# The causal mask written into the scores' PSUM banks by ScalarE instead of by TensorE, and the key's zeros made at its copy

## What was changed

ScalarE copies the mask (`mask_f`, 128 x 256, repeated four times) over both banks of the scores once per tile, after the value copies and ahead of its half of `probsT`; the score products add onto what stands there (`start=False`, as before). The four mask products of each tile are gone; once, ahead of the loop, two products with `start=True` open the banks. VectorE writes the rotated query and key with one addition into `slots`, now 512 columns, without gaps; TensorE transposes four blocks, and ScalarE's copy out of PSUM makes the two keys with zeros by scaling the key's 256 columns with a per-row factor of one or zero, twice. The transposed blocks no longer reach into the bank of the value rows, and their wait for the value copies is gone.

```diff
--- before.py
+++ after.py
@@ -35,7 +35,7 @@
 EXPERTS, FF = 8, 512
 ROUND = 12582912.0
 MASKED = -1.0e30
-CONSTANTS = 6
+CONSTANTS = 7
 EPS = 1e-5
 
 
@@ -168,8 +168,8 @@
         tokb = sb("tokb", [P, DIM])
         rope_c = sb("rope_c", [P, 2 * DIM])
         rope_s = sb("rope_s", [P, 2 * DIM])
-        mask = sb("mask", [P, DIM], BF16)
         mask_f = sb("mask_f", [P, DIM])
+        k_rows = sb("k_rows", [P, 2])
         wmax = sb("wmax", [P, 2])
         wall = sb("wall", [P, 2])
         winv = sb("winv", [P, 2])
@@ -181,7 +181,7 @@
         rot_a = sb("rot_a", [P, 2 * DIM])
         rot_b = sb("rot_b", [P, 2 * DIM])
 
-        slots = sb("slots", [P, 3 * DIM])
+        slots = sb("slots", [P, 2 * DIM])
 
         qkT = sb("qkT", [P, 6, P])
         vpair = [[sb(f"vpair{par}{b}", [P, PAIRS, 2 * VW]) for b in range(2)] for par in range(2)]
@@ -202,7 +202,7 @@
         ps_s = ps_sc[:, :].rearrange("p (bank half n) -> p bank half n", bank=2, half=2)
         ps_p = ps("ps_p", [P, 4, DIM])
         ps_qk, ps_v = ps_p[:, 0:2, :], ps_p[:, 2:4, 0:P]
-        ps_qkT = ps_p[:, 0:3, :].rearrange("p a b -> p (a b)")
+        ps_qkT = ps_p[:, 0:2, :].rearrange("p a b -> p (a b)")
         ps_o = ps("ps_o", [P, HEADS0 * VW])
 
         consts_in, weights_in = sem("consts_in"), sem("weights_in")
@@ -216,7 +216,7 @@
         qk_done, v_done = sem("qk_done"), sem("v_done")
         rot_parts, rotated, v_ready = sem("rot_parts"), sem("rotated"), sem("v_ready")
         qkT_done, qkT_ready = sem("qkT_done"), sem("qkT_ready")
-        half_scores = sem("half_scores")
+        half_scores, opened, seeded = sem("half_scores"), sem("opened"), sem("seeded")
         scores_done, shift_ready, probs_ready = sem("scores_done"), sem("shift_ready"), sem("probs_ready")
         pT_done, pT_a_ready, pT_b_ready, pv_done = (
             sem("pT_done"), sem("pT_a_ready"), sem("pT_b_ready"), sem("pv_done"))
@@ -265,14 +265,19 @@
             @block.scalar
             def _(act):
                 for dst, name in ((ident, "ident"), (posb, "pos"), (tokb, "tok_b"), (rope_c, "rope_c"),
-                                  (rope_s, "rope_s"), (mask_f, "mask0")):
+                                  (rope_s, "rope_s"), (mask_f, "mask0"), (k_rows, "k_rows")):
                     act.dma_start(dst[:, :], A[name]).then_inc(consts_in, 16)
                 act.wait_ge(weights_in, 48)
                 for name in ("wp", "wqkv", "wo"):
                     nc.scalar.copy(parts[name][0][:, :], whole[name][:, :]).then_inc(w_hi, 1)
                 act.wait_ge(consts_in, 16 * CONSTANTS)
-                nc.scalar.copy(mask[:, :], mask_f[:, :])
                 nc.scalar.copy(ident_bf[:, :], ident[:, :]).then_inc(w_hi, 1)
+
+                def seed(t):
+
+                    wait(act, shift_ready, 2 * t)
+                    nc.scalar.copy(ps_sc[:, :].rearrange("p (j n) -> p j n", n=DIM),
+                                   mask_f[:, :].unsqueeze(1).to_broadcast([P, 4, DIM])).then_inc(seeded, 1)
 
                 def normalise(t):
 
@@ -308,6 +313,8 @@
                                 ins = nc.scalar.copy(vpair[par][b][q, :, half * VW:half * VW + DK0],
                                                      ps_v[q, b, :].rearrange("p (pr d) -> p pr d", d=DK0))
                         ins.then_inc(v_ready, 1)
+                    if on(t, N):
+                        seed(t)
                     if on(t - 1, N):
                         wait(act, pT_done, t)
                         wait(act, pv_done, t - 1)
@@ -316,9 +323,14 @@
                     if on(t, N):
                         wait(act, qkT_done, t + 1)
                         wait(act, scores_done, t)
-                        nc.scalar.copy(qkT[:, :, :].rearrange("p a b -> p (a b)"),
-                                       ps_qkT).then_inc(qkT_ready, 1)
-
+                        nc.scalar.copy(qkT[:, 0:2, :].rearrange("p a b -> p (a b)"), ps_qkT[:, 0:DIM])
+
+                        for v in range(2):
+                            ins = nc.scalar.activation(qkT[:, 2 + 2 * v:4 + 2 * v, :].rearrange("p a b -> p (a b)"),
+                                                       ps_qkT[:, DIM:2 * DIM], ACT.Copy, scale=k_rows[:, v:v + 1])
+                        ins.then_inc(qkT_ready, 1)
+
+                act.wait_ge(opened, 1)
                 in_pairs(act, body, N)
                 for t in range(N, N + 3):
                     body(t, t % 2, 0)
@@ -328,8 +340,8 @@
                 nc.gpsimd.memset(neg_half[:, :], -0.5)
                 for tile in range(2):
                     for b in range(2):
-                        nc.gpsimd.memset(vpair[tile][b][:, :, :], 0.0)
-                nc.gpsimd.memset(slots[:, :], 0.0).then_inc(setup_pool, 1)
+                        ins = nc.gpsimd.memset(vpair[tile][b][:, :, :], 0.0)
+                ins.then_inc(setup_pool, 1)
                 pool.wait_ge(setup_pool, 1)
                 n = 1
                 for tile in range(2):
@@ -482,13 +494,7 @@
                                                 ALU.mult).then_inc(rot_parts, 1)
                         wait(dve, rot_parts, t + 1)
                         wait(dve, qkT_done, t)
-                        nc.vector.tensor_tensor(slots[:, 0:DIM], rot_a[:, 0:DIM], rot_b[:, 0:DIM], ALU.add)
-
-                        spread = slots[:, DIM:].rearrange("p (v pair w d) -> p v pair w d", v=2, w=2, d=DK0)
-                        ka, kb = (r[:, DIM:].rearrange("p (pair v d) -> p v pair d", v=2, d=DK0) for r in (rot_a, rot_b))
-                        for v in range(2):
-                            ins = nc.vector.tensor_tensor(spread[:, v, :, v, :], ka[:, v, :, :], kb[:, v, :, :], ALU.add)
-                        ins.then_inc(rotated, 1)
+                        nc.vector.tensor_tensor(slots[:, :], rot_a[:, :], rot_b[:, :], ALU.add).then_inc(rotated, 1)
                     if on(t - 2, N):
 
                         wait_apart(dve, res_ready, t - 1)
@@ -553,9 +559,6 @@
 
                 def scores(half):
 
-                    for bank in range(2):
-                        nc.tensor.matmul(ps_s[:, bank, half, :], ident_bf[:, :], mask[:, :], start=True, stop=False,
-                                         skip_group_check=True)
                     for cc in range(2):
                         for bank in range(2):
                             j = 2 * bank + half
@@ -572,7 +575,8 @@
                 def body(t, par, _):
                     if on(t - 1, N):
                         wait(pe, qkT_ready, t)
-                        wait(pe, shift_ready, 2 * t - 2)
+                        wait(pe, seeded, t)
+                        pe.nop(nofuse=True)
                         scores(0).then_inc(half_scores, 1)
                     if on(t - 2, N):
                         wait(pe, att_ready, 2 * t - 2)
@@ -614,8 +619,7 @@
                         transposes(ps_t, probs, PAIRS).then_inc(pT_done, 1)
                     if on(t, N):
                         wait(pe, rotated, t + 1)
-                        wait(pe, v_ready, t + 1)
-                        transposes(ps_qkT, slots, 6).then_inc(qkT_done, 1)
+                        transposes(ps_qkT, slots, 4).then_inc(qkT_done, 1)
                     if on(t - 1, N):
                         wait(pe, pT_a_ready, t)
                         wait(pe, pT_b_ready, t)
@@ -632,6 +636,10 @@
                 embed(0)
                 pe.wait_ge(consts_in, 16 * CONSTANTS)
                 pe.wait_ge(w_hi, 4)
+                for bank in range(2):
+                    ins = nc.tensor.matmul(ps_sc[:, bank * 512:(bank + 1) * 512], ident_bf[:, :],
+                                           parts["wqkv"][0][:, 0:512], start=True, stop=True)
+                ins.then_inc(opened, 1)
                 pe.wait_ge(w_lo, 3)
                 pe.wait_ge(setup_pool, 9)
                 in_pairs(pe, body, N)
@@ -1987,6 +1995,7 @@
         "rank": np.tile(EXPERTS - np.arange(EXPERTS, dtype=np.float32)[None], (P, 1)),
         "tnum": np.tile(np.arange(2 * TILES, dtype=np.float32)[None], (P, 1)),
         "mask0": np.tile(causal, (2, 4)),
+        "k_rows": (np.arange(P)[:, None] % SLOT // DK0 == np.arange(2)[None]).astype(np.float32),
         "fold": np.concatenate([np.tile(np.eye(64), (1, TOK)), np.tile(causal1, (1, TOK))], 1).astype(np.float32),
     }
 
```

## What the kernel has to compute

```python
q = proj(wq); k = proj(wk); v = proj(wv)          # (B, 16, 64, 16) each
q = _rope(q, cos, sin)
k = _rope(k, cos, sin)
scores = jnp.einsum('bhnd,bhmd->bhnm', q, k) / jnp.sqrt(jnp.asarray(dk, x.dtype))
causal = jnp.tril(jnp.ones((T, T), dtype=bool))
scores = jnp.where(causal[None, None], scores, -jnp.inf)
attn = jax.nn.softmax(scores, axis=-1)
head = jnp.einsum('bhnm,bhmd->bhnd', attn, v)
concat = head.transpose(0, 2, 1, 3).reshape(B, T, D)
return jnp.einsum('btd,ed->bte', concat, wo)
```

## Baseline

| | before |
|---|---|
| time, median of three runs | 1628.39 us |
| the profiled execution: its time / its span | 1630.63 / 1628.8 us |
| TensorE products, busy | 1344.4 us (83%) |
| VectorE, busy | 1080.2 us (66%) |
| ScalarE, busy | 777.5 us (48%) |
| GpSimd, busy | 550.0 us (34%) |
| 32 row maxima of the scores, first and last start | 33.5 and 376.3 us |
| TensorE products busy, 280 to 375 us | 90.69 of 95 us, granted clock 1.00 |

### Profiler output for the unedited kernel

How to read it: one execution, slowest core, us unless ns; L and a number is a source line. 1 busy time by engine, 2 the same in 40 slices (tenths; PEclk the granted TensorE clock), 3 DMA queues, 4 the chain that set the end, 5 groups by cost and what they waited for, 6 DMA issues and landing times. The chain is left out here.

```text
span 1628.8 us, 42288 instructions
## 1 busy us (share of the span) xinstructions
PE 1344.4 (83%) x14879; PEld 1006.6 (62%) x14903; DVE 1080.2 (66%) x2201; ACT 777.5 (48%) x1455; POOL 550.0 (34%) x707
## 2 busy tenths in 40 slices
PE   5799999994856589998989898999850399999566
PEld 3577777773233378787878787888740244444344
DVE  3677777774878677766667676777649544444477
ACT  2244444442843355544545454555423266666354
POOL 3223333320646412222222221222117466666223
PEclk9899999996865599999999999999865599999899
DMA  6010100000000430000000000000014333333564
GB/s 279 2 78 0 77 0 0 0 1 0 1 1 0 142 74 9 12 5 12 5 12 8 9 8 9 8 9 8 9 55 153 142 125 134 129 135 129 187 211 151
DMA packets 34984, 94.83 MB, mean 58 GB/s; under 512 B 5296, under 2 KB 14640, under 8 KB 33712
## 3 DMA queue, kind: packets, MB, share of 16 engines
q1 hardware_dynamic: 24496, 63.10, 11.8%
q0 software_dynamic: 9216, 28.32, 5.0%
q10 hardware_dynamic: 1152, 1.64, 0.3%
HBM read 65.78 MB, written 27.26 MB: 57 GB/s over the span
## 5 line engine op out<-in xcount | busy, mean ns | idle before, releaser
L1103 POOL TENSOR_TENSOR normed<-probs,inv 128x512 f32<-128x512 f32 x64 | 66.7, 1042 | 506.6 <-DVE inv L1191 506.6
L78 PE MATMUL ps_p<-h1T_hi,wqkv_hi 128*128 128x256 bf16 x768 | 214.9, 280 | 7.8 <-DVE h1T_lo L1136 5.5
L79 PE MATMUL ps_p<-h1T_lo,wqkv_hi 128*128 128x256 bf16 x768 | 213.7, 278 | 0.0
L80 PE MATMUL ps_p<-h1T_hi,wqkv_lo 128*128 128x256 bf16 x768 | 213.3, 278 | 0.0
L1023 ACT COPY qkv<-ps_p 64x512 f32<-64x512 f32 x192 | 110.8, 577 | 182.6 <-PE ps_p L80 182.2
L1206 DVE TENSOR_TENSOR oT_lo<-ps_o,oT_hi 64x256 bf16<-64x256 f32 x256 | 108.0, 422 | 82.2 <-ACT oT_hi L1068 79.6
L1145 DVE COPY qkv<-ps_p 64x512 f32<-64x512 f32 x192 | 131.8, 688 | 14.4 <-PE ps_p L80 9.9
L1706 ACT COPY ps_eu<-bias_e 128x1024 f32 x72 | 73.1, 1017 | 92.8 <-DVE g L1743 81.0
L1782 PE MATMUL ps_eu<-we_hi,xT_hi 128*128 x288 | 110.8, 385 | 5.2 <-issue 2.1
L1068 ACT CAST oT_hi<-ps_o 64x256 bf16<-64x256 f32 x256 | 93.9, 367 | 34.5 <-PE ps_o L1312 32.3
L1782 PE MATMUL ps_eu<-we_hi,xT_lo 128*128 x286 | 109.4, 383 | 0.8
(11 more groups left out here) (281 smaller groups left out, 3730.6 us busy)
## 6 DMA issues: line engine op xcount, KB each, us to landing
pair_g<-gated_rows SPq DMA_DIRECT2D x32, 512.0 KB, 4.0
patches<-patches_in SPq DMA_DIRECT2D x3, 3072.0 KB, 9.8
stage_we<-we_in SPq DMA_DIRECT2D x16, 512.0 KB, 4.1
qkv<-fold_in SPq DMA_DIRECT2D x2, 2048.0 KB, 17.5
h_rows<-h SPq DMA_DIRECT2D x32, 128.0 KB, 1.7
bias_e<-be_in SPq DMA_DIRECT2D x1, 4096.0 KB, 14.8
tower_out<-c_final SPq DMA_DIRECT2D x32, 128.0 KB, 3.3
patches<-patches_in SPq DMA_DIRECT2D x1, 2304.0 KB, 7.9
```

The costliest lines, as they stand in the source:

```text
L78: nc.tensor.matmul(out, sh, mh, start=first and k == 0, stop=False)
L79: nc.tensor.matmul(out, sh, ml, start=False, stop=False)
L80: ins = nc.tensor.matmul(out, sl, mh, start=False, stop=last and k == n - 1)
```

## A guess before measuring

The first stage's ring around TensorE, 10.40 us per tile, was taken to set the time. 28 turns x 0.89 = 25 us, plus about 1 for the rest, on 1628.4 gave 1654 us, with 1643 to 1661 for 8 in 10.

## Timing with the edit

Change in run time: +0.87%.

The changed kernel takes 1641.74 us (median of four runs, 1640.5 to 1645.15) against 1627.95 us (median of four): a ratio of 1.0087, 95% interval 1.0069 to 1.0104, so 13.8 us slower. The predicted time was 1654 us, with 1643 to 1661 as its range. The profiled execution of after took 1640.5 us with a span of 1638.7 us; that of before had a span of 1628.8 us.

| stretch, first to last start | before | after | difference |
|---|---|---|---|
| span's start to the first row maximum | 33.5 us | 30.7 us | -2.8 |
| first to last row maximum (first stage) | 342.8 us | 376.1 us | +33.3 |
| last row maximum to the first `oT_lo` (MLP between) | 220.7 us | 221.1 us | +0.4 |
| first to last `oT_lo` (second attention, not touched) | 606.0 us | 585.2 us | -20.8 |
| last `oT_lo` to the end | 425.8 us | 425.6 us | -0.2 |

What follows compares the result with a forecast made beforehand.

Steps and rivals of the forecast that it cites:

- the ring of waits that sets the turn: First stage, once per tile around TensorE: value products, attention rows, projections, value copies, probsT copies; one turn 10.40 us.
- The copy's own term: ScalarE's mask copy between value copies and its half of probsT: +0.89 us per turn, 25 us over 28 turns.
- The copy on the ring: First stage: ScalarE's mask copy, taken as 1.017 us, delays its half of probsT and the value products, +0.89 us per turn.
- The forecast start of the products: Value products in a steady first-stage tile: at about 311.40 us instead of 310.51.
- Mask products and transposes put at nothing: First stage: removing four mask products and two of six transposes counted as no gain on the ring.
- the forecast's argument: Ahead of the first stage's value products TensorE is idle, which speaks against its own work setting the turn (near 1597 us).
- The other stages counted as unchanged: Whole kernel: only first-stage turns were priced, 25 us plus about 1 for the rest; no term for the second attention.

## Afterwards

### Why the prediction was wrong in size

The prediction said: slower, 1654 us, because ScalarE's copy of the mask into the scores' banks stands ahead of its half of `probsT`, on the ring of waits that sets the turn, and because the TensorE work taken out is not on that ring. The kernel got slower, by 13.8 us (1.0087, interval 1.0069 to 1.0104), half of the forecast. The main cause of the loss is the one named: with the same change but the copy placed ahead of the value copies, where ScalarE had been waiting for 1.26 us, the kernel took 1602.2 us, and the kernel before with only such a copy added at the change's place took 1650.5 us, 22 us more than before. The step that failed is that only the first stage's turn was priced: the second attention, counted as unchanged, gained 21 us, while a fall of TensorE's clock in the first stage, which was in no term, cost about 13 us. The copy's own term was also too large.

- **The copy on the ring: right mechanism, mis-sized.** It was put at 0.89 us in each of 28 turns, 25 us. At full clock the turn grew by 0.65 us (10.40 and 10.57 us became 11.05 and 11.21), 18 us over the last 27 turns; the first four grew by 3 us together. The forecast start of the products was 0.25 us too late for two reasons: ScalarE begins the mask copy 0.10 us before its last value copy has ended (309.78 against 309.88 us), and TensorE follows 0.05 us after ScalarE's copy, where the forecast had taken over the 0.19 us that lay between VectorE's copy and the products before.
- **Mask products and transposes put at nothing: true of this kernel, but for a reason that was misread.** From the value products to the attention split it took 2.89 us before and 2.90 us after, with the four products gone. But the forecast's argument, that TensorE stood idle ahead of the value products, does not fit the trace of before: TensorE had no idle time there, as its six transposes of `slots` ran up to the products (309.73 to 310.57 us, the products at 310.51). So by the trace the 0.19 us were no delay of TensorE's start; it was still busy. With the copy out of the way the whole change brought the turn down by 0.21 us (10.19 and 10.34 us): VectorE's half of `probsT` starts 1.02 us after the first value copy instead of 1.15, since VectorE's additions into `slots` take 0.61 us instead of 0.74 up to the start of its next instruction, and TensorE, its four transposes already done, follows the end of both halves after 0.10 us. The changed kernel gets none of this, because there ScalarE's half ends last. So moving the copy out of the way shortened the full-clock turn by 0.86 us and not by 0.65; adding such a copy to the kernel before lengthened it by 0.80 us.
- **TensorE's clock: not in the sum, about 13 us.** Ten turns took 12.4 us, because the granted clock fell to half for part of each (0.50 to 0.53 over three microseconds); from 100 to 350 us it was 0.94 on average, before 1.00. What preceded it was one unbroken idle stretch of TensorE, 1.24 us ahead of the value products. The copy makes some 0.7 us of it, the shorter and earlier transposes the rest: with the copy alone added to the kernel before, the idle time was split into 0.26 and 0.73 us and the clock stayed full; with the transposes put back late in the changed kernel (0.26 and 0.58 us) one slow turn was left of ten. Putting the mask products back beside the rest did not help (clock 0.93), though it brought TensorE's idle time in a turn down to that of the kernel with the late transposes (1.24 to 1.40 us against 1.25 to 1.45). So the saving on the transposes made the loss larger. More work of TensorE in the gap ahead of the value products kept the clock at 0.99, more work at the scores did not (0.93); by what rule the clock falls, no run shows.
- **The other stages counted as unchanged: wrong, by 21 us.** The forecast counted the first stage alone. The second attention, whose code did not change, takes 585.2 instead of 606.0 us. Before, at the five places where the loop had gone back to its start, TensorE ran one product of the scores (at 690.21, 769.45, 849.64, 928.89 and 1007.72 us), stood for 2.36 to 2.79 us under "issue", and ran the other 31 in 1.97 us, in one of the five in 1.42 us, with a granted clock of 0.50 over two microseconds or more. After, at the same five places (721.04, 796.50, 871.77, 946.98 and 1022.49 us), the 32 products run in one piece of 1.15 us; the "issue" waits at the scores were 16.3 us in seven, and are 3.8 us in two, both ahead of the first product. The cause is where the loop stands in TensorE's stream of instructions, by a count of the program 89 places earlier since the first stage has fewer. That the place is the cause is shown both ways: 89 idle instructions put back into the changed kernel made the stage 606.8 us and the kernel 1664.2 us; 167 added to the kernel before, with nothing of the change, made the stage 587.2 us and the kernel 1612.9 us. Packets of the instruction queue in the stage went with it, 77 in the slow place and 72 in the quick one: five more, as many as there are such turns, and in each of the five waits of before one packet arrived. 167 places later does nearly the same as 89 earlier (587.2 and 585.2 us); the runs do not show why, nor at which other places in the stream the loop would have such waits.

The sum that was measured: 18 (copy on the ring, 27 turns) + 3 (the first four turns) + 13 (clock) - 3 (an earlier first tile) - 21 (code's place) = +10, against 9.9 us between the two spans. The earlier first tile may be scatter: the first row maximum came at 32.0 to 33.5 us in the three kernels in which GpSimd still zeroes `slots`, and at 30.0 to 32.5 us in the five in which it does not. A forecast with the right ring term alone, about 1649 us, would have been nearer, but only because the two missing terms partly cancel. At an equal place of the code the change costs 35.6 us, more than forecast.

### What to carry to other kernels

An engine that seems to have room (ScalarE was busy 48% of the span) has it at certain moments only: put added work where that engine waits for others, here 1.26 us ahead of the value copies for a copy of 1.01 us, and not between a producer and a copy that releases the next products; the move is worth 39 us here (1641.7 to 1602.2 us). When a change alters the number of instructions ahead of a loop, compare the later, untouched stages first, before crediting or blaming the change: here one of them moved by 21 us, more than the 13.8 us of the whole kernel. A forecast that takes an engine for idle at some point should have the row that says so: here the gap between VectorE's copy and the products was filled by TensorE's own transposes. And shortening what fills a wait can join two idle pieces into one and cost TensorE its clock: here one piece of 1.24 us went with a granted clock of 0.94 from 100 to 350 us, pieces of 0.26 and 0.58 us with 0.99.

### What was not expected of the hardware

- Met waits of no use, 89 or 167 of them, changed the time of a stage 200 us later by 21 us up and 19 us down.
- Half-speed stretches (granted clock 0.50 to 0.53) appeared with 1.24 us of unbroken idle time per turn of 11 us (ten of 27 turns) and all but vanished with 0.26 and 0.58 us, although the idle time in a turn added up to the same as in a kernel that kept its slow turns with 1.25 us in one piece. In five runs of the changed kernel with 89 waits added the times spread over 23 us (1662.34 to 1685.38), against 4 us for the kernel before beside it, and in the slowest of them the first stage, whose code is the same, took 399.0 us instead of 376.1: the same code does not get the same pattern each time. What decides which turn falls was not settled.
- ScalarE started its mask copy 0.10 us before the recorded end of its last value copy (309.78 against 309.88 us), and TensorE's products started 0.05 us after the end of the ScalarE copy that they waited for (311.40 to 311.45 us).
